# Expert weights loaded as one long row per partition, and split one expert less ahead

### What is the reference?

```python
scores = jax.nn.softmax(xf @ gate_w.T, axis=-1)
topk_w, topk_idx = jax.lax.top_k(scores, K)
...
xp = jnp.concatenate([xf, jnp.zeros((1, h), x.dtype)], axis=0)
gx = xp[buf_tok]
gu = jnp.einsum('ech,ehi->eci', gx, gate_up_proj)
g, u = jnp.split(gu, 2, axis=-1)
hid = jax.nn.silu(g) * u
eo = jnp.einsum('eci,eih->ech', hid, down_proj) * buf_w[..., None]
routed = jnp.zeros((T + 1, h), x.dtype).at[buf_tok.reshape(-1)].add(eo.reshape(-1, h))[:T]
shared = jax.nn.silu(xf @ shared_gate_w.T) * (xf @ shared_up_w.T) @ shared_down_w.T
return (routed + shared).reshape(b, s, h)
```

### What was edited?

Each expert's weights are laid out on the host as one row per partition: gate and up (6 KB), the down row of that partition (2 KB) and, for partitions 0 to 63, a second down row (2 KB). An expert is loaded by two transfers, one of 64 rows of 10 KB and one of 64 rows of 8 KB, into one of four raw slots with one semaphore. The split gate and up weights have two slots in place of three, the split down weights keep three. ScalarE and VectorE split gate and up of expert e+3 in step e (before: e+4); VectorE splits down of e+3 at the end of step e (before: e+2, ahead of the hidden rows). TensorE waits for each half of gate and up on its own. The SBUF layout is rearranged, so a few buffers of the router (`at_slot`, `hot_w`, `hot_tok`) lie elsewhere.

```diff
@@ -1102,7 +1106,10 @@
 
 GU = C * 2 * I
 HP = 2 * P
-RING = 3
+ROW = GU + 2 * D
+RAW = 4
+GU_SLOTS = 2
+DN_SLOTS = 3
 EO = 4
 
 
@@ -1152,11 +1159,10 @@
 
 
 PIECES = [("gu", 0, 0), ("gu", 0, 1), ("gu", 1, 0), ("gu", 1, 1), ("dn", 0, 0), ("gu", 2, 0), ("gu", 2, 1),
-          ("dn", 1, 0), ("gu", 3, 0), ("gu", 3, 1), ("dn", 2, 0)]
+          ("dn", 1, 0), ("dn", 2, 0)]
 LEAD = len(PIECES)
-for _e in range(E):
-    PIECES += [("gu", _e + 4, part) for part in range(2) if _e + 4 < E]
-    PIECES += [("dn", _e + 3, 0)] if _e + 3 < E else []
+for _e in range(3, E):
+    PIECES += [("gu", _e, 0), ("gu", _e, 1), ("dn", _e, 0)]
 PIECE_NO = {piece: n for n, piece in enumerate(PIECES)}
 
 
@@ -1165,19 +1171,29 @@
         return ctx.enter_context(nc.sbuf_tensor(name, shape, dt))
 
     KB = 256
-    gu_raw = sb("gu_raw", [P, RING, GU])
-    dn_raw = [sb(f"dn_raw{n}", [P, 2 * D]) for n in range(2)]
-    gu = [(sb(f"gu_hi{n}", [P, GU], F32R), sb(f"gu_lo{n}", [P, GU], F32R)) for n in range(2)]
+    HALF = GU // 2
+
+    def halves(t):
+        return t[:, 0:HALF], t[:, HALF:GU]
+
+    raw = [sb(f"raw{n}", [P, ROW]) for n in range(2)]
+    gu = [(halves(sb("gu_hi0", [P, GU], F32R)), halves(sb("gu_lo0", [P, GU], F32R)))]
+    raw.append(sb("raw2", [P, ROW]))
+    gu_hi1 = sb("gu_hi1", [P, GU], F32R)
+    sb("above_gu_hi1", [P, D])
     ssilu, shid, products = [], [], []
     for to, name in ((ssilu, "ssilu"), (shid, "shid")):
         for n in range(2):
             sb(f"above_{name}{n}", [P, 3 * D])
             to.append(sb(f"{name}{n}", [P, D])[:, :])
-    gu.append((sb("gu_hi2", [P, GU], F32R), sb("gu_lo2", [P, GU], F32R)))
-    dn2_hi = sb("dn_hi2", [P, 2 * D], F32R)
+    raw.append(sb("raw3", [P, ROW]))
+    dn_lo2 = sb("dn_lo2", [P, D], F32R)
+    gu_lo1 = [sb("gu_lo1_0", [P, HALF], F32R)[:, :]]
+    silu = [sb("silu0", [P, KB])]
     dn = [(sb(f"dn_hi{n}", [P, 2 * D], F32R), sb(f"dn_lo{n}", [P, D], F32R)) for n in range(2)]
-    dn.append((dn2_hi, sb("dn_lo2", [P, D], F32R)))
-    silu = sb("silu", [P, 2, KB])
+    gu_lo1.append(sb("gu_lo1_1", [P, HALF], F32R)[:, :])
+    silu.append(sb("silu1", [P, KB]))
+    gu.append((halves(gu_hi1), gu_lo1))
     for n, above in enumerate((3, 3, 15, 7)):
         sb(f"above_product{n}", [P, above * D])
         products.append(sb(f"product{n}", [P, D])[:, :])
...
@@ -1188,7 +1204,7 @@
     eo_more = sb("eo", [P, 2, D])
     eo = products[2:4] + [eo_more[:, n, :] for n in range(2)]
     xgT = sb("xgT_hi", [P, 2, D], F32R), sb("xgT_lo", [P, 2, D], F32R)
-    dn_raw.append(sb("dn_raw2", [P, 2 * D]))
+    dn.append((sb("dn_hi2", [P, 2 * D], F32R), dn_lo2))
     ident, tab, idx_all = kept.ident, kept.tab, kept.idx_all
 
     ps_hidT = ctx.enter_context(nc.psum_tensor("ps_hidT", [P, 512], F32))
@@ -1197,8 +1213,7 @@
     ps_gu = ctx.enter_context(nc.psum_tensor("ps_gu", [P, 2, 512], F32))
     ps_sh = ctx.enter_context(nc.psum_tensor("ps_sh", [P, 2, 512], F32))
 
-    gu_loaded = [[sem(f"gu_loaded{n}_{part}") for part in range(2)] for n in range(RING)]
-    dn_loaded = [sem(f"dn_loaded{n}") for n in range(RING)]
+    raw_loaded = [sem(f"raw_loaded{n}") for n in range(RAW)]
     gathered = [sem(f"gathered{n}") for n in range(3)]
     weights_high = sem("weights_high")
     weights_split = sem("weights_split")
...
@@ -1222,8 +1237,11 @@
     added = [sem("added0"), sem("added1")]
     summed = sem("summed")
 
-    def half(part):
-        return slice(part * GU // 2, (part + 1) * GU // 2)
+    def gate_up_of(n, part):
+        return raw[n % RAW][:, part * HALF:(part + 1) * HALF]
+
+    def down_of(n):
+        return raw[n % RAW][:, GU:ROW]
 
     def cols(n, width=P):
         return slice(n * width, (n + 1) * width)
...
@@ -1235,19 +1253,12 @@
         return max(0, n - 1) if n < LEAD_PAIRS else n
 
 
-    def load_gu(sp, n):
-        for part in range(2):
-            if n >= RING:
-                sp.wait_ge(weights_split, PIECE_NO["gu", n - RING, part] + 1)
-            sp.dma_start(gu_raw[:, n % RING, half(part)], t["gate_up"][n][:, half(part)]
-                         ).then_inc(gu_loaded[n % RING][part], 16)
-
-    def load_dn(sp, n):
-        to = dn_raw[n % RING]
-        if n >= RING:
-            sp.wait_ge(weights_split, PIECE_NO["dn", n - RING, 0] + 1)
-        sp.dma_start(to[:, 0:D], t["down"][n][0:P, :]).then_inc(dn_loaded[n % RING], 16)
-        sp.dma_start(to[0:I - P, D:2 * D], t["down"][n][P:I, :]).then_inc(dn_loaded[n % RING], 16)
+    def load_weights(sp, n):
+        if n >= RAW:
+            sp.wait_ge(weights_split, PIECE_NO["dn", n - RAW, 0] + 1)
+        to = raw[n % RAW]
+        sp.dma_start(to[0:I - P, :], t["upper"][n]).then_inc(raw_loaded[n % RAW], 16)
+        sp.dma_start(to[I - P:P, 0:GU + D], t["lower"][n]).then_inc(raw_loaded[n % RAW], 16)
 
     def load_x2T(sp, b):
         for h in range(2):
...
@@ -1264,36 +1275,26 @@
         sp.wait_ge(kept.group_full, kept.attended)
         load_x2T(sp, 0)
         sp.wait_ge(kept.item_low, kept.shared_split)
-        load_gu(sp, 0)
-        load_dn(sp, 0)
-        load_gu(sp, 1)
-        load_gu(sp, 2)
+        load_weights(sp, 0)
+        load_weights(sp, 1)
 
     def sync(sp):
 
         sp.wait_ge(kept.group_full, kept.projected)
-        load_dn(sp, 1)
-        load_gu(sp, 3)
+        load_weights(sp, 2)
 
         sp.wait_ge(sup_full, 3)
         load_x2T(sp, 1)
 
         sp.wait_ge(kept.routed, 1)
-        load_dn(sp, 2)
-        load_gu(sp, 4)
-        load_dn(sp, 3)
-        load_gu(sp, 5)
-        load_dn(sp, 4)
-        load_gu(sp, 6)
-        load_dn(sp, 5)
+        for n in range(3, 7):
+            load_weights(sp, n)
         for e in range(E):
             if e == EVENT_STEP["up", 5] + 1:
                 sp.wait_ge(sup_full, 6)
                 load_x2T(sp, 2)
             if e + 7 < E:
-                load_gu(sp, e + 7)
-            if e + 6 < E:
-                load_dn(sp, e + 6)
+                load_weights(sp, e + 7)
 
 
     def gpsimd(pool):
...
@@ -1346,15 +1347,13 @@
 
     def act_weights(act, first, past):
         for kind, n, part in PIECES[first:past]:
+            act.wait_ge(raw_loaded[n % RAW], n // RAW * 32 + 32)
             if kind == "gu":
-                act.wait_ge(gu_loaded[n % RING][part], n // RING * 16 + 16)
-                act.activation(gu[n % RING][0][:, half(part)], gu_raw[:, n % RING, half(part)],
-                               ACT.Copy).then_inc(weights_high, 1)
+                act.activation(gu[n % GU_SLOTS][0][part], gate_up_of(n, part), ACT.Copy).then_inc(weights_high, 1)
             else:
-                act.wait_ge(dn_loaded[n % RING], n // RING * 32 + 32)
-                hi, raw = dn[n % RING][0], dn_raw[n % RING]
-                act.activation(hi[:, 0:D], raw[:, 0:D], ACT.Copy)
-                act.activation(hi[0:I - P, D:2 * D], raw[0:I - P, D:2 * D], ACT.Copy).then_inc(weights_high, 1)
...
@@ -1411,16 +1410,16 @@
             if e + 1 < E:
                 high_hidT(e + 1)
             out_rows(("expert", e))
-            if e + 4 < E:
-                act_weights(act, PIECE_NO["gu", e + 4, 0], PIECE_NO["gu", e + 4, 0] + 1)
+            if e + 3 < E:
+                act_weights(act, PIECE_NO["gu", e + 3, 0], PIECE_NO["gu", e + 3, 0] + 1)
             if e + 2 < E:
                 gate(e + 2)
+            if e + 3 < E:
+                act_weights(act, PIECE_NO["gu", e + 3, 1], PIECE_NO["gu", e + 3, 1] + 1)
             if e + 4 < E:
                 high_xgT(e + 4)
             if (kind, n) in SPLITS:
                 act_high(act, SPLITS[kind, n])
-            if e + 4 < E:
-                act_weights(act, PIECE_NO["gu", e + 4, 1], PIECE_NO["gu", e + 4, 1] + 1)
             if e + 3 < E:
                 act_weights(act, PIECE_NO["dn", e + 3, 0], PIECE_NO["dn", e + 3, 0] + 1)
         for e in range(E):
...
@@ -1434,13 +1433,12 @@
         for kind, n, part in PIECES[first:past]:
             dve.wait_ge(weights_high, PIECE_NO[kind, n, part] + 1)
             if kind == "gu":
-                hi, lo = gu[n % RING]
-                subtract(dve, lo[:, half(part)], gu_raw[:, n % RING, half(part)],
-                         hi[:, half(part)]).then_inc(weights_split, 1)
+                hi, lo = gu[n % GU_SLOTS]
+                subtract(dve, lo[part], gate_up_of(n, part), hi[part]).then_inc(weights_split, 1)
             else:
-                (hi, lo), raw = dn[n % RING], dn_raw[n % RING]
-                subtract(dve, lo[:, :], raw[:, 0:D], hi[:, 0:D])
-                subtract(dve, hi[I - P:P, D:2 * D], raw[0:I - P, D:2 * D],
+                (hi, lo), down = dn[n % DN_SLOTS], down_of(n)
+                subtract(dve, lo[:, :], down[:, 0:D], hi[:, 0:D])
+                subtract(dve, hi[I - P:P, D:2 * D], down[0:I - P, D:2 * D],
...
@@ -1484,26 +1482,26 @@
         up(dve, 1)
         low_xgT(dve, 3)
         low_hidT(0)
-        dve_weights(dve, 7, PIECE_NO["gu", 3, 0] + 1)
+        dve_weights(dve, 7, LEAD)
 
         def step(e):
```

(86 more changed lines are left out.)

### Where does the old version spend its time?

How to read it: one execution, slowest core, us unless ns; L and a number is a source line. 1 busy time by engine, 2 the same in 40 slices (tenths; PEclk the granted TensorE clock), 3 DMA queues, 4 the chain that set the end, 5 groups by cost and what they waited for, 6 DMA issues and landing times.

```text
span 895.9 us, 11771 instructions
## 1 busy us (share of the span) xinstructions
PE 787.3 (88%) x3886; PEld 659.5 (74%) x3886; DVE 593.1 (66%) x1168; ACT 449.8 (50%) x801; POOL 316.4 (35%) x256
## 2 busy tenths in 40 slices
PE   6999999699996999975999899989989998997940
PEld 5888877478774787753887788978879987886830
DVE  5446658265582756742478789968789987987820
ACT  3343232232322332321333688867778877867820
POOL 1001001622007131073011356645656555654540
PEclk9999999889998899995999999999999999998975
DMA  5842261221712126300284699999999999999968
GB/s 191 290 173 95 104 226 58 85 94 62 266 47 96 59 94 233 130 2 35 74 325 148 198 322 329 319 339 309 311 311 316 326 317 316 325 327 256 277 91 177
DMA packets 69590, 180.31 MB, mean 201 GB/s; under 512 B 10192, under 2 KB 10576, under 8 KB 64976
## 3 DMA queue, kind: packets, MB, share of 16 engines
q1 hardware_dynamic: 50064, 137.65, 43.9%
q0 software_dynamic: 19472, 42.02, 21.1%
HBM read 143.33 MB, written 44.97 MB: 210 GB/s over the span
## 4 chain that ended last, share of the span: by engine, by line
PE 39%; DMA 24%; DVE 13%; issue 9%; ACT 5%; another core or an unknown queue 4%; POOL 2%; SPq 1%; DVEq 0%; ACTq 0%; POOLq 0%
DMA dn_raw<-down_in 16%; PE bank L1098 7%; PE bank L1099 7%; PE bank L1100 7%; DMA stage<-wvT_in 3%; PE bank L912 2%; DVE xn L825 2%; PE ps_gu L1098 2%; PE ps_gu L1100 2%; PE ps_gu L1099 2%; PE scores L1098 2%; DMA second_sum<-product,idx_all 1%; PE scores L1100 1%; PE bank L1078 1%
## 5 line engine op out<-in xcount | busy, mean ns | idle before, releaser
L1431 DVE TENSOR_TENSOR gu_lo<-gu_raw,gu_hi 128x768 fp32r<-128x768 f32 x128 | 121.9, 954 | 15.1 <-ACT gu_hi L1351 12.8
L418 POOL DMA_INDIRECT table<-rows,slot x72 | 75.1, 1043 | 137.3 <-DVEq L839 116.5
L1351 ACT ACTIVATE gu_hi<-gu_raw 128x768 fp32r<-128x768 f32 x128 | 107.3, 841 | 19.0 <-DMA gu_raw<-gate_up_in 9.2
L1310 POOL DMA_INDIRECT xg<-x_rows,idx_all x64 | 72.2, 1129 | 82.3 <-PE ps_xgT L1550 44.4
L1098 PE MATMUL ps_gu<-gu_hi,xgT_hi 128*128 128x384 f32 x256 | 92.7, 362 | 0.9 <-DVE xgT_lo L1431 0.9
L1100 PE MATMUL ps_gu<-gu_hi,xgT_lo 128*128 128x384 f32 x256 | 87.4, 341 | 0.0
L1099 PE MATMUL ps_gu<-gu_lo,xgT_hi 128*128 128x384 f32 x256 | 87.3, 341 | 0.0
L447 ACT ACTIVATE qT_hi<-bank 128x512 fp32r<-128x512 f32 x32 | 19.2, 599 | 115.2 <-PE bank L1100 109.7
L452 ACT ACTIVATE pbuf<-scores,negmax 128x1024 f32<-128x1024 f32 x16 | 17.9, 1117 | 114.9 <-DVE negmax L610 100.7
L1431 DVE TENSOR_TENSOR dn_lo<-dn_raw,dn_hi 128x512 fp32r<-128x512 f32 x64 | 44.3, 692 | 32.5 <-ACT dn_hi L1357 25.6
L1356 ACT ACTIVATE dn_hi<-dn_raw 128x512 fp32r<-128x512 f32 x64 | 40.3, 629 | 39.0 <-DMA dn_raw<-down_in 35.8
(11 more groups left out here) (266 smaller groups left out, 2362.3 us busy)
## 6 DMA issues: line engine op xcount, KB each, us to landing
gu_raw<-gate_up_in SPq DMA_DIRECT2D x128, 384.0 KB
dn_raw<-down_in SPq DMA_DIRECT2D x64, 256.0 KB
dn_raw<-down_in SPq DMA_DIRECT2D x64, 128.0 KB
x_rows<-pbuf SPq DMA_DIRECT2D x17, 256.0 KB, 2.1
stage<-wkT_in SPq DMA_DIRECT2D x4, 1024.0 KB, 4.8
stage<-ctxT_in SPq DMA_DIRECT2D x4, 1024.0 KB, 5.4
stage<-wvT_in SPq DMA_DIRECT2D x4, 1024.0 KB
stage<-ctx_in SPq DMA_DIRECT2D x4, 1024.0 KB, 10.4
```

Of the source, the lines that this page charges most:

```text
L418: pool.indirect_dma_start(out=table, out_offset=bass.IndirectOffsetOnAxis(ap=slot[:, i, k:k + 1], axis=0), in_=rows[:, i, k, :], in_offset ...
L1310: pool.indirect_dma_start(out=xg[:, e % 3, :], out_offset=None, in_=x2_rows, in_offset=index(("expert", e))).then_inc(gathered[e % 3], 16)
L1351: act.activation(gu[n % RING][0][:, half(part)], gu_raw[:, n % RING, half(part)], ACT.Copy).then_inc(weights_high, 1)
L1431: return dve.tensor_tensor(lo, x, hi.bitcast(F32), ALU.subtract)
```

### How long did it take before?

| what | before |
|---|---|
| time, median of 3 runs | 899.93 us |
| the profiled execution | 897.58 us |
| its span | 895.9 us |
| TensorE matmul (PE) busy | 787.3 us, 88% |
| VectorE (DVE) busy | 593.1 us, 66% |
| ScalarE (ACT) busy | 449.8 us, 50% |
| GpSimd (POOL) busy | 316.4 us, 35% |
| DMA moved | 180.31 MB, mean 201 GB/s |

### Did it help?

Run time went up by 12.1%.

The changed kernel takes 1009.68 us (median of 10 runs, 1003.84 to 1015.62) against 900.64 us for the kernel before in the same series (897.76 to 903.81). The ratio is 1.1205, with a 95% interval of 1.1171 to 1.1238: the change makes the kernel 12% slower. The profiled execution of the changed kernel has a span of 1007.6 us against 895.9 us.

What follows compares the result with a forecast made beforehand. TensorE and DMA were taken as both nearly full in the expert stage, TensorE waiting on the split's in-order queue. Winning 10 us of idle less 2 us at the start gave 900 - 8 = 892 us, 879 to 904 in 8 of 10 cases.

Steps and rivals of the forecast that it cites:

- at most about 20 us can be won: Expert stage, 520 to 840 us: TensorE idles only 19.8 us, DMA share 1.03 to 1.07; a few us more for clock.
- Fewer, longer rows should raise the DMA rate a little: Weight loads of the expert stage: fewer, longer rows raise the DMA rate a little; no size in us given.
- Half of the 19.8 us that TensorE idles is won: Expert stage: earlier down loads and down split last in a step remove part of TensorE's waits, 10 us won.
- 12 us or so: Down weights before the change: time of a load from issue to landing, issued only when its ring slot is released.
- The 2 us for the later weights of expert 3: Start of the expert stage: gate and up of expert 3 come only after routing, costing 2 us once.
- The way to the other side: Two split slots pass late loads to TensorE: 10 us more of ScalarE's 35.8, nothing won, 910 us; slower overall 0.26.

### Why was the prediction wrong?

The main cause: the change moves an expert's weights in two transfers, one into partitions 0 to 63 and one into partitions 64 to 127, and a transfer into 64 neighbouring partitions is served much more slowly than one spread over all 128. The kernel took 1009.7 us against 900.6, where 892 us had been predicted. With the 8 KB rows of all 128 partitions in one transfer, the second down rows in a small one, and every other part of the change kept, it took 899.7 us. With two transfers of 64 rows of 8 KB, each to every second partition, it took 899.7 us too, and with the same two to neighbouring partitions 982.9 (one run, far outside the 893.7 to 904.5 us of the ten runs of the other). The DMA engines had no time to spare (a share of 1.03 to 1.07 through the expert stage before), so slower rows became time: the rate in that stage fell from 304-327 to 240-254 GB/s at the same share. The stage lasted 477 us in place of 368, a factor of 1.29, where the rate from 520 to 840 us fell from 315 to 246 GB/s, a factor of 1.28.

The Trainium skill, page "SBUF — State Buffer", section "Door 1: The DMA port swizzle (why `[64,N]` ≈ `[32,N]`)", states that a transfer reaches SBUF by 16 ports, that partitions 0 to 63 lie on only 8 of them and 64 to 127 on the other 8, and gives 196 GB/s for 64 partitions against 328 for 128. The runs agree in kind: neighbouring halves were slow, and even or odd partitions, which by that map lie on all 16, were not. The size here is smaller: the queue of the weights, its bytes divided by the engines' time that they took, ran at 255 or 280 GB/s into halves against 370 or 376 with the 8 KB rows spread, with other transfers on the engines at the same time. That it is the ports is the page's explanation; the runs show that the partitions decide.

Point by point:

- That TensorE and DMA are both nearly full in the expert stage, so that at most about 20 us can be won, was rightly read from the rows; how much can be won was not tested, as no kernel came out faster. The other half of that reading was not drawn: with no time to spare on the DMA engines, the loss of rate was paid in full.
- "Fewer, longer rows should raise the DMA rate a little" is the step that failed. It looked at the length of a row and not at where the rows of one transfer go. Into the halves the rate of the weight queue while served fell to 255 GB/s, from 332 before. Long rows over all 128 partitions do raise it: 34.54 MB in 58.3% of 160 us is 370 GB/s with 8 KB rows. But all queues together then moved 319 GB/s from 600 to 760 us, against 315 before, and the time did not change.
- "Half of the 19.8 us that TensorE idles is won" failed as well. With the 8 KB rows over all 128 partitions, the kernel had all that this step counted on, a fourth slot for the down weights and their split behind the hidden rows, and TensorE still idled 19.65 us. The waits for down weights went away, and waits for the adds to DRAM came: GpSimd waited 30.2 + 26.6 + 22.9 + 14.2 = 93.9 us for them from 560 to 840 us, against 60.5 before, and pieces of 8 to 11 us of such adds stand in the chain of waits where the down loads of 12 to 18 us stood (the "12 us or so" of the prediction is the shortest of them, 11.74 us). So one wait took the place of another. That the pace of the adds now sets the time was read from that chain and not tried.
- The 2 us for the later weights of expert 3 were not measured apart; no run separates them.
- The way to the other side was put down to the two split slots, with 910 us. With both of them, and the rows spread over all partitions, the kernel takes 899.7 us, so they are not what costs; nor is it that an expert's weights are released and split only once all of them are there, which that kernel keeps. The loss came from a term that the sum did not have, and is eleven times as large as the 10 us named there.

How the loss reached TensorE in the changed kernel: the rows of the adds were served in the same time as before (median 178 ns, before 176), but between them the engines served rows of 8 and 10 KB at 532 and 635 ns on average. GpSimd waited 203 us for its adds in 380 us, ScalarE for the result buffers, VectorE for ScalarE, TensorE 59.3 us for VectorE and 23.2 us for gathered rows, and the granted clock of TensorE, with these gaps in its work, was 0.88 to 0.94 as a mean of 80 us where it had been 0.96 to 1.00. Its same 3886 matmuls were busy for 821.0 us in place of 787.3; how much of the 109 us that adds was not separated. With the same halves cut into 2 and 3 KB rows the adds were hardly late, the weights were, and the kernel took 961.1 us. That an engine takes turns between the two queues row by row would explain both; it was not measured by itself.

### What carries over to other kernels?

Where a DMA-bound stage is loaded, keep every transfer spread over all 128 partitions (or over every second one); two transfers of 64 neighbouring partitions each are not the same thing as one of 128, even with longer rows and fewer of them. Of the forms tried here a ragged part (64 rows of 2 KB) was best left as a small transfer of its own, and not used to cut the large one in two. Read the DMA share and the GB/s together: the same share with a lower rate says that each row takes longer, and the next question is where the rows go.

### What did the runs show of the hardware?

- Partitions decide a row's time: 8 KB rows into 64 neighbouring partitions took 489 ns on average, into every second partition 335, at the same sizes and counts (kernels of 982.9 and 899.7 us). In the changed kernel itself, where such weight rows take over 500 ns, the 8 KB rows of the stored activations over all 128 partitions took 324 ns (median, 614 to 620 us). The Trainium skill, page "SBUF — State Buffer", section "Can I just issue two DMAs to hit both halves?", says that only one transfer over all 128 partitions reaches all ports; two transfers of every second partition ran as fast here as one of 128 (899.73 us both), and the measurement decides.
- The slowdown spreads to other transfers that write SBUF on the same engines, and not to those that leave it: gathers went from 171 to 267 ns a record on average in the changed kernel, adds to DRAM from 178 to 181. With 8 KB weight rows in one transfer over 128 partitions gathers took 174 ns, in two of every second partition 172, in two of neighbours 252.
- Kernels with halves lose more where the rows are longer: 39 us in the kernel before with 2 and 3 KB rows; with the slots of the change, against its 899.73 us with 8 KB rows over all partitions, 61 us with 2 and 3 KB rows, 83 us with 8 KB and 110 us with 8 and 10 KB. Row length is not alone in it: 39 and 61 us have the same rows, and the last three have seven, three and two transfers per expert. What the 10 KB rows add by themselves was not run.
